# Transposing the quantised activation ahead of P V, and rounding it ahead of the scaling of hid

### What is the reference?

```python
# x: 64 sequences of 64 tokens, 512 features; 16 heads of 32
x = x + attn(cond(x, subjects) + bias, Wq, Wk, Wv, Wo)   # causal, ALiBi
x = x + ffn(cond2(x, conditions), w_up, w_down)

def act_quant(x):                      # per token, 8 bits
    scale = 127 / clip(max(abs(x)), 1e-5)
    return clip(round(x * scale), -127, 127) / scale

def ffn(h, w_up, w_down):              # 512 -> 1024 -> 512
    h = act_quant(fwht(h)) @ ternary(w_up).T       # first quantised activation: q1
    h = square(relu(h))
    return act_quant(fwht(h)) @ ternary(w_down).T  # second: q2
```

### Which lines change?

On TensorE, in the loop over the steps, the four transpositions of q1 of pair c-1 stand ahead of P V of pair c instead of behind it. On VectorE the rounding of q1 stands ahead of the scaling of hid instead of behind it. No instruction is added or removed, and the steps written out behind the loop stay as they were.

```diff
@@ TensorE
                 qk(c, 3)
-                pv(c)
                 if pair(c - 1):
                     turn_q1(c - 1)
+                pv(c)
@@ VectorE
                 if c == 1:
                     w_total(1)
                     w_scale(1)
-                if pair(c - 2):
-                    apply_scale2(c - 2)
                 if pair(c - 1):
                     round1(c - 1)
+                if pair(c - 2):
+                    apply_scale2(c - 2)
                 if pair(c - 2):
                     round2(c - 2)
```

More of the change, by code:

```diff
@@ L1281, in _ @@
                     w_scale(1)
+                if pair(c - 1):
+                    round1(c - 1)
                 if pair(c - 2):
                     apply_scale2(c - 2)
-                if pair(c - 1):
-                    round1(c - 1)
                 if pair(c - 2):
```

### Where does the old version spend its time?

How to read it: one execution, slowest core, us unless ns; L and a number is a source line. 1 busy time by engine, 2 the same in 40 slices (tenths; PEclk the granted TensorE clock), 3 DMA queues, 4 the chain that set the end, 5 groups by cost and what they waited for, 6 DMA issues and landing times.

```text
span 746.9 us, 23704 instructions
## 1 busy us (share of the span) xinstructions
PE 720.9 (97%) x9904; PEld 612.7 (82%) x9936; DVE 667.8 (89%) x1349; ACT 418.9 (56%) x842; POOL 208.7 (28%) x223
## 2 busy tenths in 40 slices
PE   8898899999999999999999999999999999998787
PEld 5787798888888888888898888888888888886563
DVE  3797999999999999999999999999999999889977
ACT  2477556555565565565656555565565565654431
POOL 1231433322233332223333322333332223331100
PEclk9999999999999999999999999999999999999999
DMA  7742111111111110111111011111110101000100
GB/s 241 246 142 65 36 51 51 29 37 40 50 52 51 52 47 21 36 51 52 51 51 51 22 43 40 51 52 52 51 46 24 65 16 32 18 31 2 32 31 29
DMA packets 37567, 39.94 MB, mean 53 GB/s; under 512 B 21204, under 2 KB 21588, under 8 KB 37460
## 3 DMA queue, kind: packets, MB, share of 16 engines
q1 hardware_dynamic: 34324, 32.04, 14.0%
q10 hardware_dynamic: 3136, 6.39, 2.5%
HBM read 30.02 MB, written 8.39 MB: 51 GB/s over the span
## 4 chain that ended last, share of the span: by engine, by line
PE 82%; DVE 11%; ACT 2%; issue 1%; DMA 1%; POOL 1%; SPq 1%; ACTq 0%; DVEq 0%
PE bank L394 43%; PE bank L546 8%; PE bank L587 6%; PE bank L420 4%; PE bank L384 4%; PE bank L528 4%; PE bank L555 4%; PE bank L466 3%; PE bank L483 3%; DVE hid L286 2%; PE bank L536 1%; PE bank L571 1%; DVE hid_max L1112 1%; POOL gT L286 1%; DVE hid L1100 1%
## 5 line engine op out<-in xcount | busy, mean ns | idle before, releaser
L286 POOL TENSOR_TENSOR gT<-gT 128x256 f32<-128x256 f32 x116 | 98.7, 871 | 418.8 <-ACT gT L803 416.5
L286 DVE TENSOR_TENSOR hid<-hid 128x512 f32<-128x512 f32 (+1 forms) x130 | 99.5, 807 | 0.2
L778 ACT ACTIVATE v_kd<-bank 64x256 f32<-64x256 f32 x128 | 48.5, 379 | 74.4 <-PE bank L394 73.3
L1422 POOL TENSOR_TENSOR s<-s,srow 128x512 f32<-128x512 f32 x64 | 67.5, 1058 | 39.1 <-DVE srow L1036 39.1
L394 PE MATMUL bank<-h_hi,wq_hi 128*128 128x256 f32 x256 | 75.4, 295 | 2.5 <-DVE wq_lo L972 2.5
L394 PE MATMUL bank<-h_hi,wk_hi 128*128 128x256 f32 x252 | 73.4, 291 | 0.0
L394 PE MATMUL bank<-h_hi,wq_lo 128*128 128x256 f32 x256 | 73.0, 285 | 0.0
L394 PE MATMUL bank<-h_lo,wq_hi 128*128 128x256 f32 x256 | 72.9, 285 | 0.0
L394 PE MATMUL bank<-h_hi,wk_lo 128*128 128x256 f32 x252 | 71.1, 282 | 0.0
L394 PE MATMUL bank<-h_lo,wk_hi 128*128 128x256 f32 x252 | 71.1, 282 | 0.0
L814 ACT ACTIVATE late<-bank 128x512 f32<-128x512 f32 x64 | 37.7, 589 | 52.5 <-PE bank L546 52.5
(11 more groups left out here) (146 smaller groups left out, 1938.1 us busy)
## 6 DMA issues: line engine op xcount, KB each, us to landing
x_in<-in_x_dram SPq DMA_DIRECT2D x32, 256.0 KB, 2.6
x_res<-in_x_dram SPq DMA_DIRECT2D x32, 256.0 KB, 3.3
out_dram<-late SPq DMA_DIRECT2D x31, 256.0 KB, 3.4
w_in<-in_L_cond_weights_dram SPq DMA_DIRECT2D x126, 16.0 KB, 2.4
bias_in<-in_fside_8xS_dram SPq DMA_DIRECT2D x62, 32.0 KB, 3.2
k_bd<-in_L_attn_Wk_dram ACTq DMA_DIRECT2D x1, 1024.0 KB, 5.5
s<-in_L_attn_Wq_dram ACTq DMA_DIRECT2D x1, 1024.0 KB, 7.7
v_kd<-in_L_attn_Wv_dram ACTq DMA_DIRECT2D x1, 1024.0 KB, 12.2
```

Of the source, the lines that this page charges most:

```text
L286: eng.tensor_tensor(dv[:, :, n], sv[:, :, 0], sv[:, :, 1], op).then_inc(done, 1)
L778: ins = act.activation(v_kd[b * T:b * T + T, c % 4, e], blocks[e * T:e * T + T, :, b, :], ACT.Copy)
L1422: pool.tensor_tensor(s[:, c % 2, hs, :], s[:, c % 2, hs, :], srow[:, 2, hs].unsqueeze(2).broadcast_to([P, 8, T]), ALU.mult).then_inc(p_pn, 1)
```

### What were the times without the change?

| what | value |
|---|---|
| time, median of 3 runs | 749.63 us (748.5 to 751.21) |
| the profiled execution's span | 746.9 us |
| TensorE matmuls (PE) busy | 720.9 us, 97% |
| VectorE (DVE) busy | 667.8 us, 89% |
| ScalarE (ACT) busy | 418.9 us, 56% |
| GpSimd (POOL) busy | 208.7 us, 28% |
| share of PE in the chain that ended last | 82% |
| one step, from P V to P V in that chain (409.95 to 431.50) | 21.55 us |

### What was predicted before the run?

The prediction took TensorE to bound the loop: 749.6 us before, less 0.09 us in some 29 steps (2.6 us), gives 747.0 us, with a range of 743.5 to 751.0.

### What happened to the run time?

New time over old: 0.9953, so close to no change.

The changed kernel takes 745.81 us (median of 20 runs, 744.24 to 748.35), the kernel before 749.36 us (20 runs, 746.4 to 751.91); the ratio is 0.9953 with a 95% interval of 0.9943 to 0.9964. It is faster by 3.5 us. The profiled execution's span is 742.4 us, against 746.9.

What follows compares the result with a forecast made beforehand.

Steps and rivals of the forecast that it cites:

- TensorE bounds the loop: In the loop, the chain of waits lies on TensorE without a break where the change acts; VectorE idles in every step.
- the early rounding: On VectorE, rounding in the wait before the scaling of hid: q1 is ready long before TensorE needs it, not worth 0.39 us.
- the wait: On VectorE, the 0.39 us wait before the copy of q1T was to move to oT_hi, P V's output.
- The size of the gap: On TensorE, four transpositions take 0.33 us against 0.24 us at the up product's pace: about 0.09 us per tile-shape change.
- The sum: Over the loop on TensorE, 0.09 us saved in some 29 steps: 2.6 us.
- The place of the gap: On TensorE, between P V (64x32) and full matmuls; P V meeting the scores, both small tiles, has one change fewer.
- The way to a slower kernel: Split of oT 0.1 us later per step, VectorE lacks slack, TensorE waits for maxima: 752.5 us; chance of slower 0.16.

### Why was the prediction right?

The forecast was 747.0 us, a gain of 2.6 us, and the measured gains are 3.5 us (745.81 against 749.36) and, timed again, 2.8 us by the ratio of 0.9962 (1.9 us by the medians, 747.19 against 749.07). The main cause of the outcome is one gap of 0.085 us fewer on TensorE in every regular step of the loop, because the 128x128 transpositions now follow the 128x128 matmuls of the Q/K product, so that the form of the tiles changes twice from there to the scores and not three times: a step takes 21.47 us in place of 21.55.

- That TensorE bounds the loop held. With a quarter of the up product left out, 0.47 us of TensorE's work in each step, the step fell by 0.45; with an added VectorE instruction of 0.2 us it did not move.
- That the early rounding is worth nothing by itself held: with the move on VectorE alone the kernel took 750.32 us, a ratio of 1.0004, and VectorE merely waited longer for the transposed q1 (0.58 us in a step, from 0.39). In the changed kernel, with both moves, the wait did move to the output of P V, as foreseen: VectorE waits 0.46 us for it. The split of that output begins 1.70 us behind the end of the Q/K product, a little earlier than before (1.83).
- That the early rounding is nevertheless needed held and was put too mildly. With the move on TensorE alone the kernel took 758.86 us: TensorE waits 0.23 us for q1 in each step, and counted from start to start the transpositions begin 0.38 us later than in the changed kernel.
- The size of the gap was read as 0.33 us for four transpositions less 4 x 0.059 at the pace of the up product, 0.09 us; measured were 0.24 us and a step 0.085 us shorter. The sum took 29 steps; the 27 regular ones bring the gain, 27 x 0.085 = 2.3 us, and with both moves in steps 1 and 2 alone the ratio to the kernel before was 0.9994 (0.9981 to 1.0006). The gap does depend on tile form: a full matmul put between P V and the scores cost 0.155 us in a step, beside the transpositions 0.05, and a 64x64 one between P V and the scores nothing. With two transpositions ahead of P V and two behind, the gain was gone (749.57 us, ratio 1.0).
- The place of the gap was told wrongly, and that the number came out all the same is in part luck. The prediction put the gap behind P V, where full matmuls follow small tiles, and took P V and the scores, both of small tiles, for neighbours without one. By the starts of the matmuls, P V pays on its way out in both orders: the last of its 64 matmuls starts about 0.15 us ahead of the transpositions in the kernel before and about 0.15 us ahead of the scores now, while its own starts are 0.01 us apart on average (0.64 us from the first to the last). What is saved is the change ahead of P V: it started 0.21 us behind the last matmul of the Q/K product, the transpositions start 0.12 us behind it, which is the pace inside that product. The 0.09 us that the prediction read off the transpositions' 0.33 us are those of the change behind them, from full tiles to the scores. Both changes go from full to small tiles and cost the same, and the count, one change fewer, is the one foretold.
- The way to a slower kernel that the prediction named, VectorE with too little slack, did not come about. VectorE's maxima end only some 0.05 us before TensorE takes them, but not because VectorE is late: it waits 0.19 us in each step for TensorE's second transform and ScalarE's copy of it, and so stays at a fixed distance behind TensorE.

The Trainium skill says in TensorEngine Tiling (Array Packing), section Key Properties, that a change of the tiling mode drains TensorE. The trace agrees in that every change of form in this stretch opens a gap: 0.09 us beyond the pace where small tiles follow full ones, and about 0.15 us between two starts behind P V's 64x32 tiles, no less before the 64x64 scores than before full matmuls. No run here shows what TensorE does within the gap.

What stays open is the 1.2 us between the first timing's 3.5 us and the 2.3 us of the steps. In the two profiles, 1.93 us of the 4.5 us between the spans is there by 58.02 and 56.09 us, before the first moved instruction has run: 1.16 us by 31 us, the rest in a wait for the load of w_down (6.08 against 5.33 us). The first part comes with TensorE's granted clock. Here is the stretch from 10 to 30 us, first of the kernel before, then of the changed kernel (from:to us, length, busy us of TensorE's matmuls and weight loads, VectorE, ScalarE and GpSimd with counts, granted clock, DMA share, GB/s):

```profile
10.00:30.00 20.00, 17.02 (x208) 15.35 (x204) 10.87 (x11) 9.41 (x16) 4.30 (x6) 0.91 0.94 332
10.00:30.00 20.00, 16.74 (x246) 14.72 (x239) 11.19 (x12) 9.89 (x17) 5.13 (x7) 1.00 0.96 338
```

In the kernel before, the clock was 0.50 (1.2 GHz) from 22 to 25 us, after TensorE had waited 2.53 us for wq_lo, a part of a weight, and the 36 matmuls behind that wait took 6.00 us up to the next group; in the first profile of the changed kernel it stayed at 1.00 (2.4 GHz) after a wait of 2.37 us, and they took 4.51 us. In the profile of the changed kernel's second timing it fell too (0.91 from 10 to 30 us), and the first up product began at 65.4 us as in the kernel before (65.39), not at 63.46. So this lead does not come from the moves. A mean clock is on record for all 20 first runs of the changed kernel, and in ten of them it was 0.998; for the kernel before it is on record in the later timings, and was that high in 8 of 47 runs. Within either kernel the runs with a higher clock are on average the shorter ones. At 0.998 the mean times are 745.2 us (10 runs) and 747.5 us (7 runs), 2.3 us apart; at 0.993 they are 746.8 (5) and 750.0 (16), 3.2 us apart. How much of the 1.2 us is the clock and how much something else is not shown.

### What carries over to other kernels?

When TensorE is never idle, look at the starts of neighbouring groups of different tile form: a group that starts later than the pace of the one before it pays for the change, and an order with fewer changes saves it once per step without any work taken away. Here that took equal forms side by side: 64x32 tiles beside 64x64 ones left the same gap as beside full ones. Such an order holds only if the moved group's input is ready in time; here the producer had to be moved on another engine too, and with the consumer moved alone the kernel was 9 us slower. An engine that ends shortly before it is needed need not be near its limit: look for the wait upstream that ties it to the engine it serves.

### What did the runs show of the hardware?

- A 64x64 bf16 matmul of 128 columns between P V and the scores cost the step nothing (21.47 us with it and without): it started 0.01 us ahead of the scores' first tile and ran beside it (0.17 + 0.88 = 1.05 us in the chain, where the scores alone had 1.03).
- One stop of TensorE cost more than the wait that the profile shows. The wait for q1 was 0.23 us and the step grew by 0.37 us: the wait is counted from the end of a matmul of 0.28 us, and without the stop the next one starts 0.12 us behind that matmul's start.
- Going from full to small tiles cost 0.09 to 0.10 us (0.21 us between two starts where the pace was 0.12; 0.155 less 0.05 us for a matmul moved between small tiles).
- Going from P V's 64x32 tiles to the 64x64 tiles of the scores left about 0.15 us between two starts, as much as going from P V to full matmuls.
- The same changed kernel ran with a granted clock of 1.00 from 10 to 30 us in one profile and 0.91 in another, and began its first up product at 63.46 and at 65.4 us.
